# The Gram product moved from the queries to the keys in a decoder layer: a full fp32 product of the context, and cross scores as three fp32r products of 128 columns

**Profiler page.** One profiled execution on the slowest core, in us unless ns is written; L12 is line 12 of the kernel. 1 busy time (PEld: TensorE's weight loads), 2 busy tenths in 40 slices (PEclk: granted clock), 3 DMA queues, 4 the chain that ended last, 5 costly groups with the idle time before them and its releaser, 6 DMA issues.

```text
span 206.2 us, 5999 instructions
## 1 busy us (share of the span) xinstructions
PE 198.6 (96%) x2417; PEld 188.5 (91%) x2417; DVE 163.1 (79%) x410; ACT 133.8 (65%) x266; POOL 85.6 (42%) x173
## 2 busy tenths in 40 slices
PE   7799998999999999999999999999999999999993
PEld 5598788999999999999998999999989999999992
DVE  1799598779679797998794994644899999998684
ACT  3557847757857958679588564245898877565520
POOL 3495864091091081373010010104789466663400
PEclk9999999999999999999999999999999999999999
DMA  6976695111111112201211200000000011020113
GB/s 181 384 250 163 182 304 161 37 42 37 38 37 36 41 40 47 60 21 35 54 29 38 46 3 0 3 0 0 0 5 0 0 54 51 3 100 3 52 54 102
DMA packets 14204, 13.89 MB, mean 67 GB/s; under 512 B 1888, under 2 KB 12768, under 8 KB 14048
## 3 DMA queue, kind: packets, MB, share of 16 engines
q1 hardware_dynamic: 13888, 13.39, 22.7%
q10 hardware_dynamic: 288, 0.12, 0.4%
HBM read 7.34 MB, written 2.10 MB: 46 GB/s over the span
## 4 chain that ended last, share of the span: by engine, by line
PE 81%; DVE 10%; ACT 3%; DMA 2%; issue 1%; DVEq 0%; SPq 0%; ACTq 0%
PE g_bank L1214 15%; PE g_bank L1199 11%; PE u_bank L1199 8%; PE u_bank L1248 6%; PE u_bank L1185 6%; PE c_bank L1214 4%; PE c_bank L1296 4%; PE o_bank L1263 4%; PE g_bank L1263 4%; PE u_bank L1239 3%; PE g_bank L1283 2%; DVE probs L812 2%; DVE rowmax L810 2%; PE u_bank L1214 2%; DMA wqkv_raw<-in_w_qkv_dram 2%; PE u_bank L1314 2%
## 5 line engine op out<-in xcount | busy, mean ns | idle before, releaser
L303 POOL TENSOR_TENSOR ve<-mv,ln_eps 128x2 f32<-128x2 f32 x16 | 3.1, 197 | 78.3 <-DVE mv L787 78.3
L493 ACT ACTIVATE probs<-probs 128x512 f32<-128x512 f32 x32 | 20.2, 630 | 17.2 <-DVE probs L812 16.7
L812 DVE TENSOR_TENSOR probs<-u_bank,rowmax 128x512 f32<-128x512 f32 x32 | 22.1, 691 | 1.1
L810 DVE TENSOR_REDUCE rowmax<-u_bank 128x8 f32<-128x512 f32 x32 | 21.6, 676 | 0.9 <-PE u_bank L1239 0.9
L501 ACT ACTIVATE probsT<-u_bank 128x512 f32<-128x512 f32 x32 | 18.5, 596 | 4.7 <-PE u_bank L1248 4.7
L1248 PE MATMUL u_bank<-first_sb,probs 128*128 128x128 f32 x128 | 18.7, 275 | 1.2 <-ACT probs L493 1.2
L1248 PEld LDWEIGHTS u_bank<-first_sb,probs 128*128 128x128 f32 x128 | 14.4, 140 | 2.2 <-ACT probs L493 1.8
L784 DVE BATCH_NORM_STATS2 bn<-x_all 128x6 f32<-128x256 f32 x32 | 12.0, 416 | 4.7 <-DMA x_all<-in_x_dram 4.4
L497 ACT ACTIVATE u_bank<-mask_full 128x512 f32<-128x512 f32 x28 | 15.2, 614 | 0.0
L1199 PE MATMUL g_bank<-hT_hi,wqkv_hi 128*128 128x256 f32 x64 | 11.5, 302 | 0.4 <-ACT hT_hi L470 0.3
L305 POOL TENSOR_TENSOR rs<-ve,minus_half 128x2 f32<-128x2 f32 x16 | 11.2, 698 | 1.3
(11 more groups left out here) (292 smaller groups left out, 618.3 us busy)
## 6 DMA issues: line engine op xcount, KB each, us to landing
v_pairs<-v_tok SPq DMA_DIRECT2D x32, 68.0 KB, 2.3
v_all<-in_ctx_dram SPq DMA_DIRECT2D x1, 2048.0 KB, 11.9
k_two<-kT SPq DMA_DIRECT2D x56, 32.0 KB, 2.0
out_dram<-x_all SPq DMA_DIRECT2D x7, 256.0 KB, 2.2
x_all<-in_x_dram SPq DMA_DIRECT2D x1, 1280.0 KB, 9.9
w_raw<-in_weights_dram SPq DMA_DIRECT2D x1, 1032.0 KB, 5.6
x_all<-in_x_dram SPq DMA_DIRECT2D x3, 256.0 KB, 4.7
wqkv_raw<-in_w_qkv_dram SPq DMA_DIRECT2D x3, 256.0 KB, 4.0
```

The costliest lines, as they stand in the source:

```text
L493: act.activation(p[:, :, :, :], p[:, :, :, :], ACT.Exp, scale=ATT_SCALE).then_inc(exp_sb, 1)
L810: dve.tensor_reduce(rowmax[:, j, :], bank, AX_X, ALU.max).then_inc(max_sb, 1)
L812: dve.tensor_tensor(probs[j][:, :, :, :].rearrange("p u h k -> p (u h) k"), bank, rowmax[:, j, :].unsqueeze(2).broadcast_to([P, TPC * KT * ...
```

**Timings so far.**

| | before |
|---|---|
| median of 3 runs | 208.0 us (207.99 to 208.18) |
| profiled execution, its own time | 208.01 us |
| its span in the profile | 206.2 us |
| granted TensorE clock | 1.0 of full speed |
| PE busy | 198.6 us, 96%, 2417 matmul records |
| DVE (VectorE) busy | 163.1 us, 79% |
| ACT (ScalarE) busy | 133.8 us, 65% |
| POOL (GpSimd) busy | 85.6 us, 42% |
| chain that ended last | PE 81%, DVE 10%, ACT 3%, DMA 2% |

**Computes.**

```python
Q = jnp.einsum('bshd,hde->bshe', xh, Wh)          # xh: layernorm(x), 2 heads of 128
K = jnp.einsum('bshd,hde->bshe', kh, Wh)          # kh: ctx_2048
scores = jnp.einsum('bshe,bthe->bhst', Q, K) / jnp.sqrt(jnp.float32(hd))
masked = scores * Dn[None, :, :, :]
A = jnp.maximum(jnp.abs(masked.sum(axis=0)), 1.0)
O = jnp.einsum('hst,bthe->bshe', A, V).reshape(b, s, dim)
```

**Patch.**

- `cross_queries`, the tiles `qpT` and `gram` (the hi and lo of G), GpSimd's two instructions that split G, and ScalarE's copies to `qpT` go away.
- `cross_keys(c)` multiplies G with the context of chunk c in plain fp32 (2 products of 256 columns). For chunk 0 it stands at the end of pass 0, ahead of `attention_turn`, into `g_bank[0]`; for chunk i = 1 to 6 it stands in pass i behind K's products and ahead of the output product of chunk i-1, into `o_bank`. For the last chunk it stays where it was.
- Its result is split into the pair `ck`: ScalarE copies hi, VectorE subtracts for lo. In passes 1 to 6 VectorE does so behind `v_out`, and TensorE waits for it ahead of `values(i, 0)`.
- `cross_scores(c)` of chunks 0 to 6 is three fp32r products for each of 2 tokens tiles and 2 heads, 12 products of 128 columns, in place of 4 plain fp32 ones of 128 columns. The last chunk's stays plain fp32.
- The context comes in two DMAs: chunk 0 (256 KB) behind the loads of x, the other seven (1,792 KB) where the one DMA was. TensorE waits for the second ahead of `cross_keys(i)` from pass 1 on; before, it waited for the context in pass 2, ahead of `cross_scores(0)`.
- ScalarE's copy of G out of `c_bank` moves forward in pass 0, ahead of the last `exps`.

```diff
+            sp.dma_start(v_all[:, 0, :, :], ctx_in[0]).then_inc(ld_ctx0, 16)
...
-            sp.dma_start(v_all[:, :, :, :], ctx_in.rearrange("c p k n -> p c k n")).then_inc(ld_ctx_all, 16)
+            sp.dma_start(v_all[:, 1:NC, :, :], ctx_in.rearrange("c p k n -> p c k n")[:, 1:NC]).then_inc(ld_ctx, 16)
...
+            def cross_keys_hi(c, bank):
+                act.wait_ge(ck_ps, c + 1)
+                copy_out(bank, ck[c % 2][0][:, :, :], ck_hi)
...
             def attention(i):            # ScalarE
                 exps(i, 0)
                 k_out(i + 1, g_bank[0])
+                if i > 0:
+                    cross_keys_hi(i, o_bank)
...
-                if i > IN_PASS:
-                    act.wait_ge(qp_ps, i)
-                    copy_out(g_bank[0], qpT[:, :, :], qp_sb)
+                if i == 0:
+                    cross_keys_hi(0, g_bank[0])
                 act.wait_ge(attT_ps, i + 1)
                 copy_out(o_bank, attT[0][:, :, :], attT_hi)
-                if gated:
-                    act.wait_ge(qp_ps, i)
-                    copy_out(g_bank[1], qpT[:, :, :], qp_sb)
...
+            def cross_keys_lo(c, bank):
+                dve.wait_ge(ck_hi, c + 1)
+                lo_of(bank, ck[c % 2], ck_lo)
...
                 v_out(i + 1, g_bank[1])  # VectorE
+                if i > 0:
+                    cross_keys_lo(i, o_bank)
                 if i + 2 < NC:
                     hT_split(i + 2, u_bank[0])
...
-            def cross_queries(c, bank, lo=None):
-                srcT = x1nT_of(c)
-                for gn, xn in ((0, 0), (1, 0), (0, 1)):
...
+            def cross_keys(c, bank, done):
+                for h in range(KT):
+                    last = pe.matmul(bank[:, h * TOK:(h + 1) * TOK], gram_sb[:, h, :], v_all[:, c, h, :],
+                                     start=True, stop=True)
+                last.then_inc(done, 1)
+
+            def cross_scores(c):
+                pe.wait_ge(x1nT_lo, c + 1)
+                pe.wait_ge(ck_lo, c + 1)
+                for t in range(TPC):
+                    at = slice(t * P, (t + 1) * P)
                     for h in range(KT):
+                        for kn, xn in ((0, 0), (0, 1), (1, 0)):
+                            last = pe.matmul(c_bank[:, h * P:(h + 1) * P], ck[c % 2][kn][:, h, at], x1nT_of(c)[xn][:, h, at],
+                                             start=(c == t == h == kn == xn == 0), stop=True, skip_group_check=True)
+                last.then_inc(sc_ps, 1)
...
                 features(g_bank[0], wqkv, D, hT, k_ps, (hT_lo, i + 2))   # TensorE, attention(i)
+                if i > 0:
+                    pe.wait_ge(ld_ctx, 16)
+                    pe.wait_ge(attT_lo, i)
+                    cross_keys(i, o_bank, ck_ps)
...
                 values_wait(i)
+                if i > 0:
+                    pe.wait_ge(ck_lo, i + 1)
                 values(i, 0, O_BANKS[0])
...
-                if i > IN_PASS:
-                    pe.wait_ge(q_sb, i + 2)
-                    pe.wait_ge(x1nT_hi, i)
-                    cross_queries(i - 1, g_bank[0], (x1nT_lo, i))
+                if i == 0:
+                    pe.wait_ge(ld_ctx0, 16)
+                    pe.wait_ge(gram_sb_done, 1)
+                    pe.wait_ge(q_sb, 2)
+                    cross_keys(0, g_bank[0], ck_ps)
                 attention_turn(o_bank, i)
-                if gated:
-                    if i == 1:
-                        pe.wait_ge(gram_lo, 1)
-                    cross_queries(i - 1, g_bank[1])
...
-            cross_queries(6, u_bank[1])
             cross_scores(5)
```

More of the change, by code:

```diff
@@ L70, in bass_decoder_layer_kernel @@
         gram_sb = sb("gram_sb", [P, KT, P])
-        gram = pair("gram", [P, KT, P])
         mask_sb = sb("mask_sb", [P, P + WINDOW], BF16)
@@ L92, in bass_decoder_layer_kernel @@
         x1nT_sets = [pair(f"x1nT{n}", [P, KT, TOK]) for n in range(4)]
-        qpT = sb("qpT", [P, KT, TOK])
+        ck = [pair(f"ck{n}", [P, KT, TOK]) for n in range(2)]
         bn1, bn2 = (sb(f"bn{n}", [P, TPC, 6]) for n in (1, 2))
@@ L174, in bass_decoder_layer_kernel @@
         c_bank = pb("c_bank")
-        ld_x0, ld_x1, ld_x2, ld_x, ld_ctx_all, ld_first, ld_wk, ld_wq, ld_wv, ld_mask, ld_const, ld_wag, ld_w = map(
-            sem, "ld_x0 ld_x1 ld_x2 ld_x ld_ctx_all ld_first ld_wk ld_wq ld_wv ld_mask ld_const ld_wag ld_w".split())
+        ld_x0, ld_x1, ld_x2, ld_x, ld_ctx0, ld_ctx, ld_first, ld_wk, ld_wq, ld_wv, ld_mask, ld_const, ld_wag, ld_w = map(
+            sem, "ld_x0 ld_x1 ld_x2 ld_x ld_ctx0 ld_ctx ld_first ld_wk ld_wq ld_wv ld_mask ld_const ld_wag ld_w".split())
         zeros_set, small_set, pool_const, first_keys, parity_set, bv_twice = map(
@@ L183, in bass_decoder_layer_kernel @@
             sem, "wqkv_hi wqkv_lo wag_hi wag_lo later_hi later_lo".split())
-        gram_ps, gram_sb_done, gram_hi, gram_lo = map(sem, "gram_ps gram_sb_done gram_hi gram_lo".split())
+        gram_ps, gram_sb_done = map(sem, "gram_ps gram_sb_done".split())
         hT_ps, k_ps, q_ps, v_ps, attT_ps, y_ps = map(sem, "hT_ps k_ps q_ps v_ps attT_ps y_ps".split())
-        x1nT_ps, w_ps, qp_ps, vx_ps, sc_ps = map(sem, "x1nT_ps w_ps qp_ps vx_ps sc_ps".split())
+        x1nT_ps, w_ps, ck_ps, vx_ps, sc_ps = map(sem, "x1nT_ps w_ps ck_ps vx_ps sc_ps".split())
         s_ps, pT_ps, pv_ps = map(sem, "s_ps pT_ps pv_ps".split())
-        k_sb, q_sb, vt_sb, x1_sb, w_sb, qp_sb, va_sb, vd_sb = map(
-            sem, "k_sb q_sb vt_sb x1_sb w_sb qp_sb va_sb vd_sb".split())
+        k_sb, q_sb, vt_sb, x1_sb, w_sb, ck_hi, ck_lo, va_sb, vd_sb = map(
+            sem, "k_sb q_sb vt_sb x1_sb w_sb ck_hi ck_lo va_sb vd_sb".split())
         kp_ps, kp_sb, xf_sb = map(sem, "kp_ps kp_sb xf_sb".split())
@@ L359, in attention @@
                     rsqrt(i - 1, mv2, ve2, rs2, ag2, pe2, ps2, ln_eps)
[L360 to L365, removed]
                 if i + 3 < NC:
@@ L513, in attention @@
                 probsT_out(i, 1)
+                if i == 0:
+                    act.wait_ge(gram_ps, 1)
+                    act.activation(gram_sb[:, :, :], halves(c_bank, KT * P), ACT.Copy).then_inc(gram_sb_done, 1)
                 exps(i, 3)
@@ L621, in _ @@
             gate_out(3, u_bank[0])
-            act.wait_ge(sc_ps, 6)
-            copy_out(u_bank[1], qpT[:, :, :], qp_sb)
             act.wait_ge(vx_ps, 6)
@@ L877, in attention @@
                     norm1_stats(i + 3)
+                if i == 0:
+                    cross_keys_lo(0, g_bank[0])
                 dve.wait_ge(attT_hi, i + 1)
@@ L1275, in attention_turn @@
                 mm.then_inc(attT_ps, 1)
-            def cross_queries(c, bank, lo=None):
-                srcT = x1nT_of(c)
-                for gn, xn in ((0, 0), (1, 0), (0, 1)):
-                    if xn == 1 and lo is not None:
-                        pe.wait_ge(*lo)
-                    for h in range(KT):
-                        last = pe.matmul(bank[:, h * TOK:(h + 1) * TOK], gram[gn][:, h, :], srcT[xn][:, h, :],
-                                         start=(gn == xn == h == 0), stop=(xn == 1), skip_group_check=True)
-                last.then_inc(qp_ps, 1)
@@ L1294, in cross_products, with last_cross_scores @@
+            def last_cross_scores():
                 for t in range(TPC):
                     for h in range(KT):
-                        last = pe.matmul(c_bank[:, h * P:(h + 1) * P], left[:, h, t * P:(t + 1) * P],
-                                         right[:, h, t * P:(t + 1) * P], start=(c == t == h == 0), stop=True,
+                        last = pe.matmul(c_bank[:, h * P:(h + 1) * P], kT[:, h, t * P:(t + 1) * P],
+                                         x1nT_full[:, h, t * P:(t + 1) * P], start=False, stop=True,
@@ L1298, in cross_products @@
                                          skip_group_check=True)
                 last.then_inc(sc_ps, 1)
[L1301 to L1309, removed]
             def cross_values(c, bank):
@@ L1334, in attention @@
                 pe.wait_ge(hT_hi, i + 2)
+                if i == 1:
+                    pe.wait_ge(ck_lo, 1)
                 if 1 < i <= IN_PASS + 1:
@@ L1347, in attention @@
                     pe.wait_ge(attT_hi, i)
-                    if i > 1:
-                        pe.wait_ge(qp_sb, i - 1)
                     tokens(both(g_bank[1]), attT, wout, D, 0, y_ps, (attT_lo, i))
@@ L1414, in _ @@
             scores(NC - 1)
-            pe.wait_ge(qp_sb, 6)
-            cross_keys(g_bank[0])
+            cross_keys(NC - 1, g_bank[0], kp_ps)
             pe.wait_ge(attT_hi, 7)
```

**After the run.** New time over old: 1.0472, so slower.

The changed kernel takes 217.8 us (median of 4 runs, 217.79 to 218.08), before 208.03: 9.8 us more, a ratio of 1.0472 with the interval 1.0454 to 1.0491.

What follows compares the result with a forecast made beforehand. TensorE was taken to have hardly a gap from pass 1's end on, so work added there sets the end. 208.0 + 5.5 (keys) - 2.2 (queries) + 4 (context) + 11.5 (scores) = about 226.5; predicted 226 us, range 213 to 230.

Steps and rivals of the forecast that it cites:

- the other case: Cross scores of chunks 0 to 6: narrow fp32r products cost no more than half a wide one; kernel about 215 us.
- four terms: Whole kernel: keys +5.5 us, queries -2.2, context +4, scores +11.5, added to 208.0 us.
- The scores: Cross scores, seven sets of 12 narrow products: plain fp32 price of 0.22 us each, 1.7 us more a set; somewhat likelier.
- The context: Pass 1: TensorE waits for seven chunks landing at about 34 us, part hidden by VectorE; 4 us.
- The keys: Passes 0 to 6: six sets at 0.87 us in full passes, 5.2 us, plus some 0.3 us in pass 0.
- The queries: Removed sets of 0.72 us: 2.2 us gained in passes 1, 2 and behind the passes, about nothing in passes 3 to 6.
- Its second reason: Passes 3 to 6: VectorE has one more subtraction of 0.69 us behind the V eviction, so removing queries gains about nothing.
- The strongest way to no slowdown: Whole kernel: cheap narrow products, DMA landing before it is wanted, smaller end-of-pass gap from earlier turns; some 208 us.

**Why the prediction had the direction right and the size too large.**

The forecast was 226 us in a range of 213 to 230, with 215 as the other case; measured are 217.8, between the two. Slower was right, and three of four terms were near: without the scores they came to 7.3 us, measured are 7.1. The step that failed is the price of the scores. The sum has a slip besides: its terms give 226.8 and not 226.5, and its scores stand at 12 us in the text and at 11.5 in the sum.

**The main cause.** Three costs on TensorE's path make up the 9.8 us. With the wait for the context in pass 1 taken away (the early DMA brought two chunks), the kernel took 213.7 us, so 4.1 us are that wait and the slow clock behind it. With four plain products for each set of scores in place of the twelve narrow ones it took 215.1 us, so the narrow ones cost 2.7 us more. And the keys' product holds TensorE 0.86 us in each of passes 2 to 6: with half of it left out, each of these passes was 0.42 to 0.44 us shorter, which makes 4.3 us if the other half costs as much. Against them stand the removed queries' products, 0.7 us each in pass 2 and behind the passes; in pass 1 their removal and the keys together leave the pass 0.5 us shorter than before once the wait is gone. 4.1 + 2.7 + 4.3 - 1.4 - 0.5 + 0.2 (pass 0) is 9.4. Of the 0.4 left, 0.2 lie in passes 3 to 6, above all in pass 5, which is 0.25 us longer than its keys and scores make it and where TensorE waits 0.3 us for VectorE's new subtraction. The other 0.2 come from how the gains were taken: without the wait pass 1 was 4.2 us shorter and the kernel 4.1, and seven sets of scores at 0.4 are 2.8 us where the kernel gave 2.7.

**The scores: the step that failed.** The prediction held that no row has an fp32r product of 128 moving columns, set the bounds at half of a wide one (0.06 us) and at the plain fp32 price (0.22 us), and took the second, 11.5 us in all. The products start 0.11 us apart, and the term is 2.7 us. Neither bound was the mechanism. With 64 moving columns the distance stayed at 0.11 us; with 64 stationary columns it fell to 0.06. So the stationary operand sets it, and what every product does anew with that operand is to load it. Read so, 128 columns take about 0.108 us (1.29 us for 12), and a product of 256 moving columns at 0.12 just covers its load, while one of 128 or 64 does not; that it is the loading is argued from the two widths and not measured by itself. The Trainium skill, TensorE: Matmul & The Clock Gate, section "LDWEIGHTS (loading the stationary operand)", has a load take about as many nanoseconds as the stationary operand has columns, divided by 1.2. That is an estimate of 107 ns for 128 columns, and the trace agrees with 108. The same page, section "Back-to-back issue gap", has about 81 ns for a stream of products of 128 columns; measured are 108 for fp32r operands, and the measurement decides. The trace of before held a hint: its transposes of 128 columns, one record each, also took 0.11 us each in the chain of waits:

```profile
62.38 0.44 PE u_bank L1248 x4
...
66.97 0.87 PE u_bank L1185 x8
```

**The context: right in sum, wrong in its parts.** The prediction had the seven chunks land at about 34 us and some of the wait hidden by VectorE, 4 us in all; measured are 4.1. They landed at 32.2, 8.8 us after the issue, sooner than seven eighths of the 11.9 us of the single DMA. Not foreseen was the clock: behind 2.67 us without work the granted clock was 0.50 (1.2 of 2.4 GHz), and the keys took 2.07 us instead of 0.86. With 24 products of zeros in the wait the clock stayed at 1.00 and the kernel gained 1.7 us, so the wait itself is 2.4 us. The earlier landing and the slow clock happened to cancel. The page named above, section "HAM oscillation — how this bites in real kernels", has TensorE fall to the lower clock across waits for a DMA; the stretch at 0.50 agrees, and two kernels that kept 1.00 behind 2.8 us in the same place do not.

**The keys: nearly right.** The prediction counted six sets in full passes, 5.2 us, and 0.3 for pass 0, which measured 0.2. Five cost their length. The one in pass 1 is hidden by more than half, because the softmax on VectorE sets that pass: without the wait it lengthens the way to the values by 0.2 us (10.6 to 10.8 us from the pass's start).

**The queries: right, by half of the reason given.** It said that their removal gains their length in passes 1 and 2 and behind the passes, and nothing in passes 3 to 6, since they filled the time in which VectorE finishes the attention output. With six products of that size put back there in each of these passes the kernel took 218.05 us, 0.2 more than without, and TensorE's 1.9 us of waits for that output were gone. Its second reason, VectorE's added subtraction, holds in one pass only: in pass 4 VectorE still stood idle for 0.76 us behind it, waiting for ScalarE's copy:

```profile
87.71 0.68 DVE L794 TENSOR_TENSOR ck_lo<-o_bank,ck_hi 128x512 fp32r<-128x512 f32 x1
89.15 0.69 DVE L794 TENSOR_TENSOR hT_lo<-u_bank,hT_hi 128x512 fp32r<-128x512 f32 x1 [0.76 <-ACT hT_hi L465]
```

**The strongest way to no slowdown**, some 208 us by the prediction, needed cheap narrow products, an early landing and shorter ends of the passes. None of them came about: the products cost 0.11 us, the DMA landed 2.7 us after it was wanted, and the ends of the passes moved by 0.1 us at most (from the start of the values to the next pass 3.3 to 3.4 us in both kernels).

**What stays open.** In the profiled runs of two other kernels, the one with half of the keys' product left out and the one with halved score products, the clock stayed at 1.00 behind an idle stretch of 2.8 us in the same place. Their stretches, in this order:

```profile
32.20:33.50 1.30, 0.95 (x6) 0.90 (x7) 0.26 (x1) 0.22 (x1) 0.40 (x1) 1.00 0.30 58
```

```profile
32.20:33.50 1.30, 1.12 (x6) 1.02 (x7) 0.15 (x1) 0.00 (x0) 0.31 (x1) 1.00 0.28 50
```

Of four runs of the first, three had a mean granted clock of 0.999 or 1.0 and took 213.56 to 214.14 us, and one had 0.992 and took 215.26. With the queries' products put back, TensorE idled for 2.56 us, worked on at 1.00 for another microsecond, and only then the clock fell, to 0.61 between 33.5 and 34.5 us and to 0.50 behind that. What decides between the two levels was not tried. Nor was the keys' product tried at the end of the passes, in the gap that the queries left.

**What to carry to other kernels.**

Work taken out of a place where the engine would wait anyway is no gain, and work put into a stretch without gaps costs its length: moving a product between them needs a look at what ends last in each place. Splitting a plain fp32 product of 128 moving columns into three fp32r ones with 128 stationary columns loses: here 3 x 0.108 us against 0.22. With 256 moving columns it gains: 3 x 0.12 against 0.43 (0.87 us for two). And a wait that is moved ahead of a long ordered stream can bring two bills, the wait and the slower clock behind it. Load the first piece that is needed by itself: with two chunks of the context in the early DMA the kernel took 213.7 us instead of 217.8.

**What the runs showed of the hardware that was not expected.**

- An fp32r product with 128 stationary columns holds TensorE 0.108 to 0.12 us whether it has 64, 128 or 256 moving columns; with 64 stationary and 128 moving columns it is 0.06 us.
- 2.67 us without work in a kernel that was otherwise at clock 1.00 brought the granted clock down to 0.50, and 1.7 us of device time were lost by it; with 24 products of zeros in the wait it stayed at 1.00. Behind idle stretches of 2.77 and 2.82 us two other profiled runs kept 1.00, and one program ran both ways (0.999 to 1.0 in three runs, 0.992 in the fourth, which took over 1 us longer).
